# Mixed expert tiles in whole quarters of the hidden size instead of eighths, in a single-core attention + routed-FFN kernel

## Chip, cores and metric

The kernel runs on one core of a Trainium2 chip. The metric is the device time of one execution in microseconds (us); less is better. The kernel before was timed three times: 456.64 us median, 452.38 to 457.90.

## What is computed

The input is 2 x 1024 tokens of width 256. A cross-attention block with 16 heads runs first; after it every token is sent to one of 8 experts (the one with the largest router logit), each a gated feed-forward net of hidden size 1024. Cut to the part that the change touches:

```python
x = x + xcond(_layernorm(x), ctx, ctx, tau, delta, ...)         # attention
x2 = _layernorm(x)
top1 = argmax(softmax(x2 @ router_w + router_b))                # one expert per token
for i in range(8):
    h = x2 @ w1[i] + b1[i]                                      # 256 -> 2048
    a, g = split(h, 2)                                          # 1024 + 1024
    y = (a * sigmoid(g)) @ w2[i] + b2[i]                        # 1024 -> 256
    out = out + where(top1 == i, y, 0)
x = x + out
```

## The kernel before, in words

Attention, router and the ranking of tokens by expert fill the first 200 us; the change is in what follows, the expert stage.

**Tiles.** Tokens are sorted by expert into 19 tiles of 128: 16 "full" ones, whose tokens all have one expert, and 3 "mixed" ones (`MIXED_TILES`), which consist of four pieces of 32 tokens, each piece with an expert of its own. A gather by GpSimd (`gather`, L791) brings the rows of a tile into `slot_io`; TensorE turns the normalised half (`turn_in`, L1179), ScalarE copies it back (`copy_in`, L1413), GpSimd adds the second bias (`start_y`, L817 and L820).

**Quarters.** The hidden size 1024 is worked in four quarters of 256 hidden columns, because only the weights of two quarters for all experts fit on the chip (`w_sb`, two buffers). The first quarter is unrolled and includes the gathers; the other three run in one loop on each engine (`Fori`, L1270, L1473, L1911). SyncE loads the next quarter's weights meanwhile and counts `quarter_ready`.

**Items.** In a quarter the work is a list of items. A full tile is one item: ScalarE moves its up-weights to a fixed place (`move_w1`, L1418), TensorE multiplies them with the tile (`up_blocks`, L1185: 16 instructions of 128 columns into one bank of 512 columns), VectorE adds the bias (`bias`, L1851), ScalarE makes the gate (`gates`, L1434), VectorE multiplies (`gated`, L1863), TensorE multiplies down (`down`, L1233: 4 instructions of 256 columns), VectorE adds the result to the tile (`add_y`, L1889). A mixed tile takes two items ("tasks"), each an eighth of the hidden size: 256 columns up (`up`, L1214: 16 instructions, the four pieces in four 32-lane parts of the array), then bias (L1855), gate (L1436), multiply (L1866), a transpose on TensorE (`turn_u`, L1225), a copy (`copy_u`, L1874) and the product down (L1239: 8 instructions). The weights of piece 0 are read in place; those of pieces 1 to 3 are first copied into `w_piece`, by VectorE (L1880, L1881) and ScalarE (L1426, L1428), one copy for the up half and one for the down half. `w_piece` has two buffers, one for even and one for odd tasks (`task % KH`, and `KH` is 2).

**Order.** `items_of` (L105) writes out the list: `FIRST_ITEMS` for the first quarter, `LATER_ITEMS` for the other three. With F a full item and M a mixed one, a later quarter is 3F M 2F M 3F M 2F M 3F M 2F M 1F: 22 items. At step j TensorE does up of item j, down of item j-2, and the transpose of j-1. VectorE does bias(j), add_y(j-2), copy_u(j-1), gated(j), and the piece copies of a mixed item two steps ahead. ScalarE does move_w1(j+2), the piece copies three and two steps ahead, copy_in, gates(j).

**Ring.** Banks and intermediate buffers form a ring of three slots: item j uses slot `j % RING`. `slot_used` (L471) makes an engine wait until the item that had the slot before is done with it, `back` items earlier. Within a quarter `back` is 3. Across a quarter's end it follows from the length of the list: 22 items leave a remainder of 1, so item 0 has the slot of item 21, the item right before it.

**Row of biases.** Mixed items need a bias per lane: a table in DRAM, written by SyncE in four transfers (L667), from which GpSimd gathers 128 rows for each mixed item (`load_b1`, L804) into one of two `b1_lane` buffers. Each such gather waits until the bias of the mixed item two before is added. GpSimd's queue also holds the 19 stores of the result (L846), behind the last `load_b1`.

Of the kernel before, what the change touches and what calls it, by code (L numbers as in the profile page):

```python
# [77 lines left out]
UP_W = KD * 2 * P  # L78
BIAS_ROWS = QUARTERS * KH
# [37 lines left out]
LATER_ITEMS = items_of((3, 2, 3, 2, 3, 2, 1))  # L117
ITEMS = len(FIRST_ITEMS)
TASKS = MIXED_TILES * KH


def tile_of(item):
    return item[1] if item[0] == "full" else FULL_TILES + item[1] // KH
# [3 lines left out]


def item_at(n):

    return (FIRST_ITEMS if n < ITEMS else LATER_ITEMS)[n % ITEMS]

# [17 lines left out]
def constants():  # L150
# [21 lines left out]
        "bias_row": np.tile(EXPERTS * KH * (np.arange(BIAS_ROWS) // KH) + np.arange(BIAS_ROWS) % KH, (P, 1)),  # L172
# [16 lines left out]
def build(nc, x, ctx_t, tau, delta, wq, bq, wk, bk, wv, bv, wo, bo, rw, rb, weights, b1, b2, const, ones, minus_ones, out,  # L189
# [3 lines left out]
    with ctx:  # L193
# [12 lines left out]
        lane_row = sb("lane_row", [P, MIXED_TILES, BIAS_ROWS + 1], U32)  # L206
# [111 lines left out]
        lane_2f = sb("lane_2f", [P, MIXED_TILES], stack=early)  # L318
# [7 lines left out]
        w1_now = sb("w1_now", [P, RING, KD, 2 * HQ])  # L326
        w_piece = sb("w_piece", [P, 2, PIECES - 1, UP_W + DIM])
        hidden = sb("hidden", [P, RING, HIDDEN_BLOCKS, P])
        gate = sb("gate", [P, RING, KH, P])
        act_ut = sb("act_ut", [P, RING, KH, P])  # L330
        act_u = sb("act_u", [P, 2, P])
        b1_lane = sb("b1_lane", [P, 2, 2 * P])
# [5 lines left out]
        h_ps, y_ps, xin_ps = banks[0:3], banks[3:6], banks[6:8]  # L338
# [25 lines left out]
        b1_loaded = [sem(f"b1_loaded{n}") for n in range(2)]  # L364
# [122 lines left out]
        def w_piece_free(engine, q, task):  # L487

            if task >= 2:
                items = FIRST_ITEMS if isinstance(q, int) and q == 0 else LATER_ITEMS  # L490
                engine.wait_ge(y_ready, ITEMS * q + position_of(task - 2, items) + 1)
            elif not isinstance(q, int) or q > 0:
                engine.wait_ge(y_ready, ITEMS * q - ITEMS + position_of(TASKS + task - 2, LATER_ITEMS) + 1)

        def piece_number(task, at):
            return FULL_TILES + PIECES * (task // KH) + at

        def up_half(expert, h):
            return w_sb[:, bass.ds(expert, 1), 0:KD * 2 * HQ].rearrange("p o (g h n) -> p (o g) h n", h=KH, n=P)[:, :, h, :]

        def down_half(expert, h):
            at = KD * 2 * HQ + h * DIM
            return w_sb[:, bass.ds(expert, 1), at:at + DIM].rearrange("p o n -> p (o n)")

        b1_table = q_parts.rearrange("c d w s -> (c d w) s")[0:EXPERTS * BIAS_ROWS, :].bitcast(F32)
# [52 lines left out]
        def _(sp):  # L558
# [122 lines left out]
        def _(pool):  # L681
# [112 lines left out]
            def load_b1(q, task):  # L794

                n = TASKS * q + task
                if n >= 2:
                    before_last = n - 2
                    items = FIRST_ITEMS if before_last < TASKS else LATER_ITEMS
                    pool.wait_ge(biased, ITEMS * (before_last // TASKS) + position_of(before_last % TASKS, items) + 1)  # L800
                else:
                    pool.wait_ge(b1_stored, 16 * 2 * KH)
                at = KH * q + task % KH
# [1170 lines left out]
```

## Time and profile before

| what | us |
|---|---|
| median of three runs (lowest, highest) | 456.64 (452.38, 457.90) |
| the profiled execution's own time | 459.55 |
| its span, from the first to the last instruction | 457.7 |
| TensorE busy | 402.8 (88%) |
| VectorE busy | 275.9 (60%) |
| ScalarE busy | 234.9 (51%) |
| GpSimd busy | 122.4 (27%) |
| mean of one bias add L1851, gate L1434, gated L1863, add L1889 | 0.69, 0.42, 0.45, 0.42 |
| one gather L791, from issue to landing (median) | 4.0 |

Times in the trace count from the start of the span. "TensorE x16" in the chain of waits is a run of 16 instructions; each 32-bit product is two instructions on TensorE. "Busy" does not say that an engine bounds: what ends the waits of a stretch does. A releaser is the engine and line whose signal ended an idle time; "issue" is idle time for which no releaser shows.

### The profile page before, as it was taken

To read this page: it belongs to the slowest core of one execution; us is meant where nothing else is said; L and a number is where in the kernel's file an instruction comes from. 1 tells how busy PE (TensorE), PEld (TensorE's weight loads), DVE (VectorE), ACT (ScalarE), POOL (GpSimd) and SP (SyncE) were. 2 spreads that over 40 slices of the span, in tenths; PEclk is the share of its full clock that TensorE was granted. 3 is DMA by queue.
4 is the path that set the end of the run, shared out by engine and by line. 5 is a ranking of instruction groups with operands and counts; after the bars stand their busy time and mean duration, and the time that the engine had idled before them with its cause. 6 is when DMAs were issued, how large, how long until landed. Compare 5 with 4: busy or idle time off the path is not lost.

```text
span 457.7 us, 9283 instructions
## 1 busy us (share of the span) xinstructions
PE 402.8 (88%) x3021; PEld 291.0 (64%) x3021; DVE 275.9 (60%) x762; ACT 234.9 (51%) x444; POOL 122.4 (27%) x170
## 2 busy tenths in 40 slices
PE   6979897998997988849999999998999989995781
PEld 3545353565553457539887778787888878884550
DVE  3787866675677638714776465665566555663250
ACT  3217366564565562018677566564656645662230
POOL 5092550110110101088891101011001100017421
PEclk9879799997999999788999999999999999999596
DMA  7667590710013732257775139100490000003100
GB/s 225 148 158 148 122 254 4 163 48 27 25 66 105 296 116 94 97 173 254 265 251 155 23 135 398 57 14 23 171 395 18 13 23 11 11 11 103 69 23 34
DMA packets 26663, 54.08 MB, mean 118 GB/s; under 512 B 7042, under 2 KB 17286, under 8 KB 26502
## 3 DMA queue, kind: packets, MB, share of 16 engines
q1 hardware_dynamic: 21002, 41.48, 28.2%
q0 software_dynamic: 4112, 11.19, 8.6%
q10 hardware_dynamic: 1516, 0.99, 1.0%
q8 instruction: 18, 0.29, 0.3%
q14 instruction: 15, 0.12, 0.1%
HBM read 39.20 MB, written 7.01 MB: 101 GB/s over the span
## 4 chain that ended last, share of the span: by engine, by line
PE 74%; DVE 8%; issue 7%; ACT 3%; DMA 3%; SPq 1%; ACTq 1%; POOL 0%; DVEq 0%; POOLq 0%
PE bank L1185 26%; PE bank L1233 13%; PE bank L1214 5%; PE bank L968 3%; PE bank L978 3%; PE bank L1239 3%; PE bank L1053 3%; PE bank L917 3%; PE bank L880 3%; PE bank L956 2%; PE bank L1028 2%; DVE row_max L1587 2%; ACT probs L1338 1%; PE bank L1080 1%; PE bank L1179 1%
## 5 line engine op out<-in xcount | busy, mean ns | idle before, releaser
L1185 PE MATMUL bank<-slot_io,w_now 128*128 128x128 f32 x1024 | 130.3, 282 | 7.0 <-issue 5.7
L1185 PEld LDWEIGHTS bank<-slot_io,w_now 128*128 128x128 f32 x1024 | 125.7, 197 | 14.8 <-issue 9.7
L1418 ACT ACTIVATE w_now<-w_sb 128x1024 f32 x66 | 68.9, 1046 | 24.2 <-PE bank L1185 13.1
L1851 DVE TENSOR_TENSOR hidden<-bank,b_sb 128x512 f32<-128x512 f32 x64 | 44.2, 691 | 60.8 <-PE bank L1185 53.4
L1233 PE MATMUL bank<-w_sb,act_ut 128*128 x256 | 69.9, 397 | 1.9 <-issue 1.6
L1434 ACT ACTIVATE gate<-hidden 128x256 f32<-128x256 f32 x64 | 26.7, 417 | 77.7 <-DVE hidden L1851 76.1
L1587 DVE TENSOR_REDUCE row_max<-bank 128x3 f32<-128x462 f32 (+1 forms) x96 | 53.3, 580 | 20.6 <-PE bank L917 20.3
L804 POOL DMA_INDIRECT b_lane<-q_parts,lane_row x24 | 23.0, 958 | 153.8 <-DVE hidden L1855 152.5
L1338 ACT ACTIVATE probs<-bank 128x512 f32<-128x512 f32 x80 | 46.1, 598 | 28.4 <-PE bank L956 19.3
L1233 PEld LDWEIGHTS bank<-w_sb,act_ut 128*128 128x128 f32 x256 | 44.9, 195 | 14.4 <-issue 10.8
L1889 DVE TENSOR_TENSOR slot_io<-bank,slot_io 128x256 f32<-128x256 f32 x88 | 37.1, 421 | 18.5 <-PE bank L1233 12.9
L691 POOL TENSOR_SCALAR var<-mv 128x1 f32<-128x1 f32 (+2 forms) x18 | 4.1, 230 | 133.7 <-DVE mv L1624 103.9
L917 PE MATMUL bank<-k_stack,q_stack 99*128 99x154 bf16 x256 | 34.4, 247 | 4.6 <-DMA q_stack<-q_split 3.1
L917 PEld LDWEIGHTS bank<-k_stack,q_stack 99*128 99x128 bf16 x256 | 22.9, 105 | 24.3 <-issue 15.4
L1863 DVE TENSOR_TENSOR act_ut<-hidden,gate 128x256 f32<-128x256 f32 x64 | 28.5, 446 | 12.1 <-PE bank L1233 6.7
L1214 PE MATMUL bank<-w_sb,slot_io 128*32 x96 | 25.4, 388 | 5.0 <-issue 5.0
L1426 ACT ACTIVATE w_piece<-w_sb 128x512 f32 x48 | 29.4, 613 | 0.0
L1214 PE MATMUL bank<-w_piece,slot_io 128*32 128x256 f32 x288 | 27.0, 388 | 1.0 <-issue 1.0
L956 PE MATMUL bank<-q_stack,k_stack 102*128 102x512 bf16 x64 | 25.2, 400 | 0.1
L846 POOL DMA_INDIRECT out_dram<-slot_io,slot_row x19 | 19.0, 1001 | 18.8 <-DVE slot_io L1889 14.9
L791 POOL DMA_INDIRECT slot_io<-rows,slot_row x19 | 18.6, 978 | 17.0 <-DVE tile_expert L1798 13.4
L978 PE MATMUL bank<-probs,v_main 128*32 128x512 f32 x128 | 17.5, 623 | 5.4 <-ACT probs L1338 5.3
(190 smaller groups left out, 582.7 us busy)
## 6 DMA issues: line engine op xcount, KB each, us to landing
w_sb<-in_weights_dram SPq DMA_DIRECT2D x32, 768.0 KB, 6.3
q_stack<-q_split SPq DMA_DIRECT2D x18, 256.0 KB, 5.4
rows<-row_buf SPq DMA_DIRECT2D x17, 256.0 KB, 2.0
x_sb<-in_x_dram SPq DMA_DIRECT2D x4, 512.0 KB, 6.3
b_sb<-in_b_dram SPq DMA_DIRECT2D x1, 1024.0 KB, 5.0
k_stack<-k_split SPq DMA_DIRECT2D x12, 77.0 KB
q_stack<-q_split ACTq DMA_DIRECT2D x6, 128.0 KB, 3.4
q_stack<-q_split SPq DMA_DIRECT2D x6, 128.0 KB, 4.1
```

The lines of the kernel that those rows point to most:

```text
L917: ins = pe.matmul(score_bank(c, i)[:, CTX * n:CTX * (n + 1)], q_stack[0:STACK, stack_slot(c), at, P * t:P * (t + 1)], k_stack[0:STACK, c / ...
L956: ins = pe.matmul(st_ps[n % 2][:, :], k_stack[0:STACK_T, c // 2, stack_at(4 * g + j), 0:HEAD_ROWS], q_stack[0:STACK_T, stack_slot(c), stac ...
L978: pe.matmul(o_ps[group % 2][32 * j:32 * j + 32, :], v_main[:, c // 2, 4 * g + j, :], probs[:, (n + j) % PROBS, :], start=False, stop=True, ...
L1185: ins = pe.matmul(h_ps[j % RING][:, P * m:P * (m + 1)], w1_now[:, j % RING, k, P * m:P * (m + 1)], slot_io[:, tile, P * k:P * (k + 1)], st ...
L1214: ins = pe.matmul(h_ps[j % RING][lanes, 0:2 * P].rearrange("p (g n) -> p g n", n=P), slot_io[:, tile, P * k + PIECE * at:P * k + PIECE * ( ...
L1233: ins = pe.matmul(y_ps[j % RING][:, 0:DIM], act_ut[:, j % RING, k, :], down_half(buffer + experts[number], k), start=(k == 0), stop=(k == ...
L1338: act.activation(probs[:, n % PROBS, :], st_ps[n % 2][:, :], ACT.Exp, scale=SCALE).then_inc(probs_ready, 1)
L1418: act.activation(w1_now[:, j % RING, :, :].rearrange("p k n -> p (k n)"), w_sb[:, bass.ds(buffer + experts[number], 1), 0:KD * 2 * HQ].rea ...
L1426: act.activation(w_piece[:, task % KH, at - 1, 0:UP_W].rearrange("p (g n) -> p g n", n=P), up_half(expert, task % KH), ACT.Copy)
L1587: dve.tensor_reduce(row_max[:, c % 2, m, t, first:first + k], score_bank(c, i)[:, 0:k * CTX].rearrange("p (h s) -> p h s", s=CTX), AX_X, A ...
L1851: dve.tensor_tensor(hidden[:, j % RING, :, :], h_ps[j % RING][:, :].rearrange("p (m n) -> p m n", n=P), b1_now.to_broadcast([P, HIDDEN_BLO ...
L1889: dve.tensor_tensor(y, y_ps[j % RING][:, 0:DIM], y, ALU.add).then_inc(y_added, 1)
```

## The change

A mixed tile becomes one item per quarter instead of two: 512 columns up, like a full tile, two transposes, and a product down over two halves. The list of a later quarter becomes 4F M 5F M 5F M 2F, 19 items; that of the first 6F M 4F M 4F M 2F. `w_piece` has one buffer instead of two, with whole experts' quarters in it, and one copy per piece instead of two; `b1_lane` has one buffer; the table of biases is written by one transfer. The last item of a quarter gets a fourth ring slot, whose banks are those of the turned inputs (`xin_ps`). `slot_used` counts back to the item that had the same slot.

```diff
-UP_W = KD * 2 * P
+UP_W = KD * 2 * HQ
...
-        if n < MIXED_TILES * KH:
+        if n < MIXED_TILES:
...
-FIRST_ITEMS = items_of((5, 2, 2, 2, 2, 2, 1))
-LATER_ITEMS = items_of((3, 2, 3, 2, 3, 2, 1))
+FIRST_ITEMS = items_of((6, 4, 4, 2))
+LATER_ITEMS = items_of((4, 5, 5, 2))
...
+def ring(j):
+    return RING if j == ITEMS - 1 else j % RING
...
-        w1_now = sb("w1_now", [P, RING, KD, 2 * HQ])
-        w_piece = sb("w_piece", [P, 2, PIECES - 1, UP_W + DIM])
+        w1_now = sb("w1_now", [P, RING + 1, KD, 2 * HQ])
+        w_piece = sb("w_piece", [P, PIECES - 1, EXPERT_W])
...
-        h_ps, y_ps, xin_ps = banks[0:3], banks[3:6], banks[6:8]
+        h_ps, y_ps, xin_ps = banks[0:3] + banks[6:7], banks[3:6] + banks[7:8], banks[6:8]
...
-            if j < RING:
-                back = j + ITEMS - max(i for i in range(ITEMS) if i % RING == j)
-            else:
-                back = RING
+            back = next(d for d in range(1, ITEMS + 1) if ring((j - d) % ITEMS) == ring(j))
...
-            if task >= 2:
+            if task >= 1:
                 items = FIRST_ITEMS if isinstance(q, int) and q == 0 else LATER_ITEMS
-                engine.wait_ge(y_ready, ITEMS * q + position_of(task - 2, items) + 1)
+                engine.wait_ge(y_ready, ITEMS * q + position_of(task - 1, items) + 1)
...
-            for g in range(2):
-                for h in range(KH):
-                    sp.dma_start(b1_table[h::KH, P * g:P * (g + 1)], b1_rows[KH * g + h::2 * KH, :]).then_inc(b1_stored, 16)
+            sp.dma_start(b1_table.rearrange("r (m c) -> (r m) c", c=P), b1_rows[:, :]).then_inc(b1_stored, 16)
...
-                if n < 2:
-                    load_b1(0, n)
-                if 2 <= n < 2 + MIXED_TILES:
-                    load_b2(n - 2)
-                if n in (8, 12, 15):
-                    load_b1(0, {8: 2, 12: 3, 15: 4}[n])
-            load_b1(0, 5)
+                if n in (0, 5, 11):
+                    load_b1(0, (0, 5, 11).index(n))
+                if 1 <= n <= MIXED_TILES:
+                    load_b2(n - 1)
...
-                        ins = pe.matmul(h_ps[j % RING][lanes, 0:2 * P].rearrange("p (g n) -> p g n", n=P),
-                                        slot_io[:, tile, P * k + PIECE * at:P * k + PIECE * (at + 1)],
-                                        piece_up(number, at, buffer, k), start=(k == 0), stop=(k == KD - 1))
+                        ins = pe.matmul(h_ps[ring(j)][lanes, :], slot_io[:, tile, P * k + PIECE * at:P * k + PIECE * (at + 1)],
+                                        piece(number, at, buffer, 2 * HQ * k, 2 * HQ * (k + 1)),
+                                        start=(k == 0), stop=(k == KD - 1))
...
-                    for at in range(PIECES):
-                        lanes = slice(PIECE * at, PIECE * (at + 1))
-                        ins = pe.matmul(y_ps[j % RING][lanes, 0:DIM], act_ut[:, j % RING, 0, lanes],
-                                        piece_down(number, at, buffer), start=True, stop=True)
+                    for k in range(KH):
+                        for at in range(PIECES):
+                            lanes = slice(PIECE * at, PIECE * (at + 1))
+                            ins = pe.matmul(y_ps[ring(j)][lanes, 0:DIM], act_ut[:, ring(j), k, lanes],
+                                            piece(number, at, buffer, UP_W + DIM * k, UP_W + DIM * (k + 1)),
+                                            start=(k == 0), stop=(k == KH - 1))
...
-                act.activation(w_piece[:, task % KH, at - 1, 0:UP_W].rearrange("p (g n) -> p g n", n=P),
-                               up_half(expert, task % KH), ACT.Copy)
-                act.activation(w_piece[:, task % KH, at - 1, UP_W:], down_half(expert, task % KH), ACT.Copy).then_inc(w_by_act, 1)
+                act.activation(w_piece[:, at - 1, :], weights_of(buffer + experts[piece_number(task, at)], 0, EXPERT_W),
+                               ACT.Copy).then_inc(w_by_act, 1)
...
-                dve.tensor_copy(w_piece[:, task % KH, 0, 0:UP_W].rearrange("p (g n) -> p g n", n=P), up_half(expert, task % KH))
-                dve.tensor_copy(w_piece[:, task % KH, 0, UP_W:], down_half(expert, task % KH)).then_inc(w_by_dve, 1)
+                dve.tensor_copy(w_piece[:, 0, :], weights_of(buffer + experts[piece_number(task, 1)], 0, EXPERT_W)
+                                ).then_inc(w_by_dve, 1)
```

## Rows read from the trace of the kernel before

**Rows 1.** The page's part 4: the chain that ended last, by engine.
```profile
PE 74%; DVE 8%; issue 7%; ACT 3%; DMA 3%; SPq 1%; ACTq 1%; POOL 0%; DVEq 0%; POOLq 0%
```

**Rows 2.** Busy time by stretch, third quarter: PE, PEld, DVE, ACT, POOL, clock, DMA.
```profile
320.00:376.16 56.16, 54.53 (x470) 45.14 (x471) 33.83 (x85) 33.14 (x63) 5.67 (x6) 1.00 0.35 126
```

**Rows 3.** Chain of waits in the third quarter: start us, us, what.
```profile
328.50 1.00 PE bank L1214 x16
329.50 1.06 PE bank L1233 x4
330.56 1.78 PE bank L1185 x16
332.34 0.87 PE bank L1233 x4
333.32 1.79 PE bank L1185 x16
335.11 0.57 PE bank L1239 x8
335.67 0.86 PE bank L1214 x16
...
342.71 1.98 PE bank L1185 x16
```

**Rows 4.** Timeline where the third quarter begins: start us, us, engine, line, [idle before].
```profile
317.18 1.03 PE L1233 MATMUL bank<-w_sb,act_ut 128*128 x4
317.66 1.06 ACT L1418 ACTIVATE w_now<-w_sb 128x1024 f32 x1 [3.29 <-PE bank L1185]
...
319.17 0.69 DVE L1851 TENSOR_TENSOR hidden<-bank,b_sb 128x512 f32<-128x512 f32 x1
...
320.00 2.05 PE L1185 MATMUL bank<-slot_io,w_now 128*128 128x128 f32 x16 [0.31 <-DVE hidden L1851]
...
320.63 1.06 ACT L1418 ACTIVATE w_now<-w_sb 128x1024 f32 x1 [0.26 <-issue]
```

**Rows 5.** Chain of waits, the last items of the last quarter.
```profile
439.70 1.80 PE bank L1185 x16
...
445.78 2.02 PE bank L1233 x4
...
448.53 0.97 POOL out_dram L846
```

**Rows 6.** Busy instances by group, third quarter: copies on ScalarE and VectorE.
```profile
L1418 ACT ACTIVATE w_now<-w_sb 128x1024 f32 x16 | 16.7, 1043 | 3.6 <-PE bank L1185 3.3 <-issue 0.3
...
L1426 ACT ACTIVATE w_piece<-w_sb 128x512 f32 x12 | 7.4, 613 | 0.0
...
L1880 DVE COPY w_piece<-w_sb 128x512 f32 x6 | 2.5, 422 | 0.0
...
L1881 DVE COPY w_piece<-w_sb 128x256 f32 x6 | 1.7, 287 | 0.0
```

**Rows 7.** Chain of waits in the attention stage: four-part products of 512 columns.
```profile
92.90 0.86 PE bank L978 x8
```

**Rows 8.** Timeline of GpSimd in the first quarter: two gathers that follow each other.
```profile
220.01 0.97 POOL L791 DMA_INDIRECT slot_io<-rows,slot_row  x1 [0.16 <-issue]
...
221.90 0.96 POOL L791 DMA_INDIRECT slot_io<-rows,slot_row  x1 [0.16 <-issue]
```

**Rows 9.** Transfers by queue while the third quarter begins, 317 to 321 us: all there were.
```profile
q0 software_dynamic: 48, 0.13, 12.0%
```

**Rows 10.** Chain of waits: one place in the third quarter, then the same in the last.
```profile
367.44 1.79 PE bank L1185 x16
...
418.79 4.96 issue
...
435.42 1.79 PE bank L1185 x16
```

**Rows 11.** Timeline of GpSimd in the last quarter: one of 12 stores in a row.
```profile
413.26 0.98 POOL L846 DMA_INDIRECT out_dram<-slot_io,slot_row  x1 [0.30 <-issue]
```

More of the change, by code:

```diff
@@ L363, in build @@
         gathered = [sem(f"gathered{j}") for j in range(SLOT_TILES)]
-        b1_loaded = [sem(f"b1_loaded{n}") for n in range(2)]
+        b1_loaded = sem("b1_loaded")
         b2_loaded = [sem(f"b2_loaded{n}") for n in range(MIXED_TILES)]
@@ L830, in _ @@
                     gather(ARRIVALS[n + GATHERED_AHEAD])
[L831 to L837 removed]
+                if n in (0, 5, 11):
+                    load_b1(0, (0, 5, 11).index(n))
+                if 1 <= n <= MIXED_TILES:
+                    load_b2(n - 1)
             for q in range(1, QUARTERS):
[L839 removed]
+                for task in range(MIXED_TILES):
                     load_b1(q, task)
             for j in range(ITEMS):
[L842 to L847 removed]
+                tile = tile_of(LATER_ITEMS[j])
+                pool.wait_ge(y_added, ITEMS * (QUARTERS - 1) + j + 1)
+                pool.indirect_dma_start(out, bass.IndirectOffsetOnAxis(slot_row[:, 1, tile:tile + 1], 0),
+                                        slot_io[:, tile, DIM:2 * DIM], None).then_inc(s_out, 16)
             pool.wait_ge(s_out, 16 * SLOT_TILES)
@@ L1184, in up_blocks, with piece @@
                     for k in range(KD):
-                        ins = pe.matmul(h_ps[j % RING][:, P * m:P * (m + 1)], w1_now[:, j % RING, k, P * m:P * (m + 1)],
+                        ins = pe.matmul(h_ps[ring(j)][:, P * m:P * (m + 1)], w1_now[:, ring(j), k, P * m:P * (m + 1)],
                                         slot_io[:, tile, P * k:P * (k + 1)], start=(k == 0), stop=(k == KD - 1))
                 return ins
-            def piece_up(task, at, buffer, k):
+            def piece(task, at, buffer, first, last):
                 if at == 0:
-                    return up_half(buffer + experts[piece_number(task, 0)], task % KH)[:, 2 * k:2 * k + 2, :]
-                return w_piece[:, task % KH, at - 1, 2 * P * k:2 * P * (k + 1)].rearrange("p (g n) -> p g n", n=P)
-            def piece_down(task, at, buffer):
-                if at == 0:
-                    return down_half(buffer + experts[piece_number(task, 0)], task % KH)
-                return w_piece[:, task % KH, at - 1, UP_W:]
+                    return weights_of(buffer + experts[piece_number(task, 0)], first, last)
+                return w_piece[:, at - 1, first:last]
             def up(q, j, items, buffer):
@@ L1261, in _ @@
                     load_expert(FIRST_ITEMS[j + 1][1])
-                if j + 2 < ITEMS and FIRST_ITEMS[j + 2][0] == "mixed" and FIRST_ITEMS[j + 2][1] % KH == 0:
+                if j + 2 < ITEMS and FIRST_ITEMS[j + 2][0] == "mixed":
                     load_expert(piece_number(FIRST_ITEMS[j + 2][1], 0))
@@ L1424, in move_piece, with gates @@
                 w_piece_free(act, q, task)
-                expert = buffer + experts[piece_number(task, at)]
-                act.activation(w_piece[:, task % KH, at - 1, 0:UP_W].rearrange("p (g n) -> p g n", n=P),
-                               up_half(expert, task % KH), ACT.Copy)
-                act.activation(w_piece[:, task % KH, at - 1, UP_W:], down_half(expert, task % KH), ACT.Copy).then_inc(w_by_act, 1)
-            def gates(n, j, kind):
+                act.activation(w_piece[:, at - 1, :], weights_of(buffer + experts[piece_number(task, at)], 0, EXPERT_W),
+                               ACT.Copy).then_inc(w_by_act, 1)
+            def gates(n, j):
                 slot_used(u_ready, act, n, j)
                 act.wait_ge(biased, n + 1)
-                if kind == "full":
-                    act.activation(gate[:, j % RING, :, :], hidden[:, j % RING, KH:2 * KH, :], ACT.Sigmoid).then_inc(gate_ready, 1)
-                else:
-                    act.activation(gate[:, j % RING, 0, :], hidden[:, j % RING, 1, :], ACT.Sigmoid).then_inc(gate_ready, 1)
+                act.activation(gate[:, ring(j), :, :], hidden[:, ring(j), KH:2 * KH, :], ACT.Sigmoid).then_inc(gate_ready, 1)
             def load_expert(j):
```

119 lines of the change are left out of this document (52 added, 67 removed).

## The prediction

> **What bounds the kernel now.** I read the chain of waits first. TensorE has 74% of it [rows 1], so the question for each edit is whether it shortens TensorE's line of work or fills a gap in it. Next, the busy time by stretch. In a later quarter TensorE is busy 54.53 of 56.16 us at a granted clock of 1.00, while VectorE has 33.83 and ScalarE 33.14 [rows 2]: there is room on both, and almost none on TensorE. The change touches only this stage (the first quarter, three quarters in the loop, the tail).
>
> Then the chain inside a quarter, item by item [rows 3], which gives four prices:
> - A full item: 1.78 up and 0.87 down, 2.65 us.
> - A mixed item (an eighth): 0.86 up when another four-part product stands ahead of it, 1.00 when a full one does; so 0.14 for entering the four-part form. Its down in the chain is 0.57, which holds that 0.14, so 0.43 by itself.
> - Leaving the four-part form: the next product takes 1.06 instead of 0.87 (a down) or 1.98 instead of 1.78 (an up), about 0.19. One visit to the form thus costs 0.14 + 0.19 = 0.33.
> - A transpose: 0.11, the gap between the end of the down at 332.34 + 0.87 and the next up at 333.32.
>
> In the list 3F M 2F M 3F M 2F M 3F M 2F M 1F the visits are: six ups and six downs, of which three downs lead straight into the next mixed up (where two full items lie between), so 9. The sum is 16 x 2.65 + 6 x (0.86 + 0.43) + 6 x 0.11 + 9 x 0.33 = 42.40 + 7.74 + 0.66 + 2.97 = 53.77. The quarter takes 56.16. The 2.39 left lie at its end.
>
> What happens there is in the timeline [rows 4]. TensorE's last down before the end is over at 318.21, and the up of the new quarter's item 0 starts at 320.00. It waits for the bias add of item 21, because items 21 and 0 share a slot. That add is late (319.17) because of ScalarE's queue: at step 20 ScalarE first issues the weight copy for the next item 0, which must wait until TensorE is through with item 21 (3.29 us idle, start 317.66, 1.06 long), and the gate of item 20 stands behind it; VectorE in turn has the multiply of item 20 ahead of the bias add of item 21. The gap is 1.79 with one transpose in it; the rest of the 2.39 is the late start of the items that follow. The profile shows the same shape at all three quarter ends.
>
> **The change, part by part.**
>
> *Products.* A mixed tile needs 16 up instructions of 512 columns instead of 2 x 16 of 256, 16 down instead of 2 x 8, and two transposes either way. Columns streamed are equal, so only a fixed cost per instruction could go. The trace has this shape elsewhere: 8 four-part products of 512 columns take 0.86 us [rows 7], so 16 take 1.72, just twice today's 0.86. I take 0 for it.
>
> *Visits.* With 4F M 5F M 5F M 2F no mixed down meets a mixed up: 6 visits instead of 9. That is 3 x 0.33 = 0.99 less for each later quarter, 2.97 in all. The first quarter has 6 visits before (two full items lie between all its mixed ones) and 6 after: nothing.
>
> *Quarter ends.* Item 0 gets the slot of item 15 of the quarter before, four items back; item 1 that of 16, item 2 that of 17; item 18 has the fourth slot alone. All three waits are over four items ahead, the weight copy of the next item 0 no longer waits for the item being multiplied, and the gate is free. The 2.39 goes at three ends: 7.17. What is late next? The turn of the loop itself: register work and a branch on every engine, hidden today behind the wait for the bias. The trace does not show its cost on TensorE. Bounds: nothing, if the queue runs ahead, and 2.39, if something else fills the whole gap. The nearest row is ScalarE's first copy after its own turn, 0.26 idle with no releaser [rows 4]. I take 0.26, 0.78 for three.
>
> The Trainium skill (Runtime: NRT & Kernel Launch, section on instruction fetch mechanics) says that a taken branch to code outside the pages an engine holds must wait for a transfer of that page. By it each turn would show a stall; the first rival below has what that is worth. The trace speaks against it here: at this turn the only traffic was GpSimd's gather queue [rows 9], no instruction queue.
>
> *Tail.* Today the last up ends at 441.5 (439.70 + 1.80) and the last store starts at 448.53: 7.05, with the same queue stall as at a quarter's end; the last product down then takes 2.02 instead of 0.87, half the speed, after TensorE has waited [rows 5]. After the change, from the end T of the last up: mixed down 1.00, leaving 0.19, down of item 17 0.87, so T + 2.06. The chain for item 18 (bias 0.69, gate 0.42, an add of 0.42 that waits for the mixed down, multiply 0.42 to 0.45) is through at about T + 1.9, so its down ends at T + 2.9 and its add at T + 3.4. The last three stores follow each other on GpSimd at 0.97 + 0.30 = 1.27 [rows 11]: the first at about T + 1.75, the last at T + 4.3. Gain 7.05 - 4.3, about 2.7. Its ends: 0 (a stall at half speed stays) and 3.4 (no queueing of stores).
>
> *Piece copies.* One copy of 1536 columns takes on ScalarE 1.043 + 0.430 = 1.47 (the step from 512 to 1024 columns is 0.430), on VectorE 0.422 + 2 x 0.27 = 0.96 (0.135 for 256 columns) [rows 6]. Less work in all than the two copies each of two tasks, and neither engine bounds. But with one buffer a copy waits for the down of the mixed item before. In a later quarter five full items lie between; the copy three items ahead is issued one item after that down is queued, behind a weight copy of 1.04, and the wait has ended by then. In the first quarter only four lie between: ScalarE waits there about 2 us in its queue, with a copy of a turned input and a gate behind it. Followed item by item, its second copy and VectorE's copy end 0.1 to 0.2 after TensorE could start the mixed up, at two places. I take 0.4 for both; 0 and 1.5 are the ends (a whole copy late at one of them).
>
> *GpSimd's queue.* 12 gathers of biases instead of 24. In the first quarter the second now stands after the sixth tile and waits for the bias of the first mixed item; behind it are the start of tile 16 and the gathers of seven tiles. Released at the bias, the first of these gathers is issued about 3 us later and lands 4.0 after that (the page's median), some 7 us, while TensorE turns that tile four items (over 10 us) later. Then one gather each 1.9 us [rows 8] against 2.65 or more per item. Cost 0; if the cover were gone, some 2 us. The table's one transfer instead of four: SyncE is not waited for there. Cost 0.
>
> *Not touched.* The last quarter holds a loss of another kind: what is 4.96 of "issue" on TensorE and slow going after it, while GpSimd stores results one after the other [rows 10, 11]. The same item starts at 435.42 instead of 367.44 + 56.16 = 423.60, so 11.8 us are lost. VectorE and TensorE both start late with no releaser to see. After the change the stores are released by the second mixed item (step 10 of 19) instead of the fourth (step 13 of 22), with 9 stores due instead of 10: the same burst. I leave its 11.8 in.
>
> **The sum.** 7.17 + 2.97 + 2.7 - 0.78 - 0.4 = 11.66 less. On the profiled execution's own 459.55 (span 457.7 and 1.85 around it) that is 447.9. The profiled execution lies 2.9 above the median of 456.64; taken from the median, 445.0. A measurement of this kernel tells about 2%, 9.1 us, from no change: the limit is 447.5.
>
> **Rivals.**
>
> 1. *The turn of the loop takes the place of the wait* (by a branch's cost, a fetch of code, or another engine's first instruction). Price: 7.17 - 0.78 = 6.39 of the gain stay away, gain 5.27, 451.4. For: nothing in the trace shows TensorE's turn uncovered. Against: ScalarE's 0.26, and no instruction traffic at the turn. This is also what the skill's rule on branches would give. Chance 0.20.
>
> 2. *The stall among the stores goes away*, since the order of stores against items shifts. Price: 11.8 more, 433.2. For: no cause is seen, so it may be a matter of phase. Against: the burst is as long as before. Chance 0.09.
>
> 3. *The single piece buffer puts the copies on the path.* Place: ScalarE's queue three items ahead of each mixed item. Price: if all copies (2 x 1.47 + 0.96 = 3.9) lay open at the 11 mixed items that follow another, 43 us, so 488. It decides at 11.66 / 11 = 1.06 us open per mixed item; from there the kernel is no faster, and at 1.9 it is 2% slower. For: in the first quarter the slack is about nothing. Against: in the loop it is some 3 us. Chance 0.05.
>
> 4. *The change does little else than said*, but the visits and the tail give nothing: 7.17 - 0.78 - 0.4 = 6.0, 450.6. Chance 0.06.
>
> **How the numbers follow.** Forecast 445.0, chance 0.60. Its own range is 441 to 449: the turn at 0 to 1.3, the tail at 1 to 3.4, the first quarter at 0 to 1.5, and runs of before that differ by 5.5 us. The range 440 to 453 takes in rivals 1 and 4 and leaves out 2 and 3 and the forecast's edges. Below 447.5 lie about 0.51 of the forecast's 0.60 and rival 2: 0.60. Rivals 1 and 4, the rest of the forecast, and the mild part of rival 3 are within 2%: 0.37. Slower by over 2%: 0.03.
>
> **What would show it.** Right: loop quarters of 53.1 us (56.16 - 2.39 - 0.99 + 0.26) in the busy time by stretch; ups of mixed items of 1.7 in the chain; ScalarE's idle of 3.29 ahead of the weight copy at a quarter's end gone; the first up of a quarter within 0.5 of the work before it; last store 4.3 after the last up. Wrong: a gap of over 1 us at the turn (rival 1); last quarter no longer than the others (rival 2); mixed ups that wait for `w_piece` copies inside the loop (rival 3); an up of a mixed item well over 1.72, which would undo the equal price of the products.

## The result and the profile after

The kernel after takes 441.38 us (median of ten runs, 436.37 to 444.34), the kernel before beside it 456.59 (ten runs, 452.38 to 458.87). The ratio is 0.9635, 95% interval 0.9582 to 0.9689: 16.7 us less, with 14.2 to 19.1 as the interval's ends. (Ratios compare the fast runs of both kernels alone; the two medians over all runs differ by 15.2.) The forecast was 11.66 less (a ratio of 0.974), so the kernel is faster as forecast, and by more: the forecast's size lies outside the interval. Taken on the 456.64 that the prediction started from, the ratio gives 440.0, the lower edge of its 440 to 453.

The profiled execution took 437.88 (span 436.1). The attention stage, the same code in all kernels here, ends anywhere from 186.5 to 194.7 us in the 14 profiles of this study (the granted clock of the first 180 us is 0.97 in the earliest, spread_first, and 0.92 in the latest, gather_3); so profiles are compared from GpSimd's first gather on. From there to the end of the span it is 264.1 us before (193.6 to 457.7), 263.9 in a second profile of before, and 247.7 after (188.4 to 436.1): 16.4 less, which agrees with the ratio.

Part 4 of the page after, by engine, answers to [rows 1]: still TensorE.
```profile
PE 73%; DVE 7%; issue 6%; ACT 5%; DMA 3%; ACTq 1%; SPq 1%; POOL 1%; DVEq 0%; POOLq 0%
```
Busy time by stretch after, third and last quarter, each from the up of its item 0 to 52.80 later (the length of the third; columns as in [rows 2]):
```profile
309.35:362.15 52.80, 52.80 (x423) 43.74 (x423) 32.12 (x63) 31.42 (x42) 2.84 (x3) 1.00 0.35 134
362.15:414.95 52.80, 48.15 (x346) 40.47 (x346) 26.39 (x52) 27.10 (x35) 15.22 (x15) 0.90 0.12 41
```
In the third, as in the second, TensorE is busy all the time: 52.80 of 52.80, where [rows 2] had 54.53 of 56.16. The last one holds a hole, and GpSimd is five times as busy there (15.22): the stores.

The chain of waits after, where the third quarter begins and around its first mixed item, answers to [rows 3 and 4]:
```profile
308.35 1.00 PE bank L1220 x16
309.35 1.98 PE bank L1168 x16
311.33 0.86 PE bank L1213 x4
...
320.15 1.85 PE bank L1192 x16
322.00 1.06 PE bank L1213 x4
...
325.93 1.79 PE bank L1168 x16
327.72 1.00 PE bank L1220 x16
328.72 1.98 PE bank L1168 x16
```
The loop turns at 309.35: the mixed down of the old quarter ends and the up of the new item 0 starts in the same hundredth. A mixed up (L1192) takes 1.85 with the 0.14 of entering the form, so 1.71; a mixed down (L1220) 1.00; the product behind is an up of 1.98 or a down of 1.06. ScalarE at the same place, in the timeline after:
```profile
309.23 0.42 ACT L1413 ACTIVATE gate<-hidden 128x256 f32<-128x256 f32 x1 [1.51 <-DVE hidden L1827]
309.76 1.06 ACT L1400 ACTIVATE w_now<-w_sb 128x1024 f32 x1
```
A weight copy for the new quarter follows the gate ahead of it with no idle time of note, where [rows 4] had 3.29.

The groups of copies after, third quarter, answer to [rows 6]:
```profile
L1400 ACT ACTIVATE w_now<-w_sb 128x1024 f32 x16 | 16.7, 1044 | 0.1
L1407 ACT ACTIVATE w_piece<-w_sb 128x1536 f32 x6 | 8.8, 1468 | 0.0
...
L1856 DVE COPY w_piece<-w_sb 128x1536 f32 x3 | 2.9, 955 | 0.0
```
One piece copy costs 1.468 on ScalarE and 0.955 on VectorE (worked out ahead: 1.47 and 0.96), and none of them waits in the loop.

The tail in the chain after answers to [rows 5]:
```profile
421.72 1.79 PE bank L1168 x16
423.51 1.04 PE bank L1220 x16
...
427.82 0.97 POOL out_dram L829
```
The last up ends at 423.51, the last store starts 4.31 later (before 7.05, forecast 4.3).

Where the time went, by stretch:

| stretch | before | after | less | forecast |
|---|---|---|---|---|
| first quarter, up of its item 0 to up of the next item 0 | 60.45 | 58.38 | 2.07 | 1.02 |
| second and third quarter | 112.33 | 105.60 | 6.73 | 6.24 |
| last quarter, up of item 0 to end of the last up | 65.32 | 61.36 | 3.96 | 1.70 |
| to the start of the last store | 7.05 | 4.31 | 2.74 | 2.7 |
| to the end of the span | 9.17 | 8.28 | 0.89 | 0 |
| sum | 254.32 | 237.93 | 16.39 | 11.66 |

(The forecast column is the prediction's terms put where they fall. A quarter end's 2.39 is a gap of 1.79 - 0.11 = 1.68 ahead of item 0 and 0.71 behind it: 1.68 - 0.26 - 0.4 for the first quarter, 2 x (2.39 + 0.99 - 0.26) for the next two, 0.71 + 0.99 for the last.) The largest excess is in the last quarter, 2.26, and that quarter holds the loss among the stores, which the prediction left as it was. This is what most experiments went to.

The place of that loss after, in the chain of waits, answers to [rows 10]:
```profile
398.24 1.98 PE bank L1168 x16
400.22 0.22 PE bank L1213
400.44 0.06 issue
400.50 0.38 PE bank L1213
400.87 0.35 issue
...
404.07 0.83 PE bank L1168 x3
404.90 1.28 issue
...
409.75 0.58 PE bank L1168 x2
410.33 1.71 PE bank L1213 x4
412.05 3.03 PE bank L1168 x16
```
The same stretch in the timeline after: the gather of biases at the head of the row, its first and last store (it has ten, 1.27 apart), and the instructions with which VectorE and ScalarE go on.
```profile
392.64 0.95 POOL L793 DMA_INDIRECT b_lane<-q_parts,lane_row  x1 [15.75 <-DVE hidden L1831]
393.90 1.00 POOL L829 DMA_INDIRECT out_dram<-slot_io,slot_row  x1 [0.31 <-issue]
...
405.42 0.97 POOL L829 DMA_INDIRECT out_dram<-slot_io,slot_row  x1 [0.30 <-issue]
...
406.92 0.42 DVE L1865 TENSOR_TENSOR slot_io<-bank,slot_io 128x256 f32<-128x256 f32 x1 [7.72 <-remote]
407.02 1.48 ACT L1407 ACTIVATE w_piece<-w_sb 128x1536 f32 x1 [6.42 <-remote]
```
One up of 16 instructions, with no wait between them in the code, takes from 401.93 to 410.33 instead of 1.79; VectorE and ScalarE stand idle for 7.72 and 6.42, with a releaser that the profile can only call remote; both go on half a us after the row of stores has ended (405.42 + 0.97 = 406.39), and TensorE's last hole ends at 409.75. Not all of the loss is holes: from 406.39 to 412.05 the granted clock is 0.50, the lower of its two levels (1.2 GHz), after a stretch in which TensorE was busy for 3.25 of 6.17 (400.22 to 406.39, clock 0.83), and the down and the up behind the holes take 1.71 and 3.03 instead of 0.87 and 1.79, 2.08 more. The mixed ups of the last quarter lie 26.27 apart over this place (389.67 to 415.94) instead of 16.72: 9.55 are lost, where [rows 10] gave 11.8.

### The profile page after: what moved, and what is told of

It reads as the page before. It is cut to its first block, busy times and chain, and to the rows that moved or that the text cites. A ratio compares the mean times of both kernels' runs of the same rounds, so it can differ in the third digit from the quotient of the medians.

```text
span 436.1 us, 8479 instructions
## 1 busy us (share of the span) xinstructions
PE 390.9 (90%) x2829; PEld 281.7 (65%) x2829; DVE 266.6 (61%) x678; ACT 227.4 (52%) x360; POOL 111.3 (26%) x158
## 4 chain that ended last, share of the span: by engine, by line
PE 73%; DVE 7%; issue 6%; ACT 5%; DMA 3%; ACTq 1%; SPq 1%; POOL 1%; DVEq 0%; POOLq 0%
PE bank L1168 26%; PE bank L1213 12%; PE bank L1192 5%; PE bank L951 4%; PE bank L961 3%; PE bank L1036 3%; PE bank L1220 3%; PE bank L900 3%; PE bank L863 3%; PE bank L939 2%; ACT probs L1320 2%; PE bank L1011 2%; DVE row_max L1563 2%; DMA delta_sb<-in_delta_dram 1%; PE bank L839 1%
## 5 line engine op out<-in xcount | busy, mean ns | idle before, releaser
L1168 PEld LDWEIGHTS bank<-slot_io,w_now 128*128 128x128 f32 x1024 | 127.3, 197 | 17.8 <-issue 15.5
L1413 ACT ACTIVATE gate<-hidden 128x256 f32<-128x256 f32 x76 | 31.6, 415 | 74.7 <-DVE hidden L1827 62.0
L1213 PE MATMUL bank<-w_sb,act_ut 128*128 x256 | 68.2, 388 | 0.4 <-issue 0.3
L793 POOL DMA_INDIRECT b_lane<-q_parts,lane_row x12 | 11.4, 949 | 151.4 <-DVE hidden L1831 151.1
L1865 DVE TENSOR_TENSOR slot_io<-bank,slot_io 128x256 f32<-128x256 f32 x76 | 32.2, 424 | 18.7 <-remote 7.7
L1407 ACT ACTIVATE w_piece<-w_sb 128x1536 f32 x24 | 35.3, 1470 | 10.2 <-remote 6.4
L900 PE MATMUL bank<-k_stack,q_stack 99*128 99x154 bf16 x256 | 33.2, 240 | 4.1 <-DMA q_stack<-q_split 2.9
L1192 PE MATMUL bank<-w_sb,slot_io 128*32 x48 | 22.8, 598 | 1.0 <-DVE w_piece L1856 1.0
L781 POOL DMA_INDIRECT slot_io<-rows,slot_row x19 | 19.1, 1008 | 16.1 <-DVE tile_expert L1774 12.5
L1192 PE MATMUL bank<-w_piece,slot_io 128*32 128x512 f32 x144 | 23.0, 598 | 0.0
```

The source lines that it names most:

```text
L900: ins = pe.matmul(score_bank(c, i)[:, CTX * n:CTX * (n + 1)], q_stack[0:STACK, stack_slot(c), at, P * t:P * (t + 1)], k_stack[0:STACK, c / ...
L1168: ins = pe.matmul(h_ps[ring(j)][:, P * m:P * (m + 1)], w1_now[:, ring(j), k, P * m:P * (m + 1)], slot_io[:, tile, P * k:P * (k + 1)], star ...
L1192: ins = pe.matmul(h_ps[ring(j)][lanes, :], slot_io[:, tile, P * k + PIECE * at:P * k + PIECE * (at + 1)], piece(number, at, buffer, 2 * HQ ...
L1213: ins = pe.matmul(y_ps[ring(j)][:, 0:DIM], act_ut[:, ring(j), k, :], weights_of(buffer + experts[number], UP_W + DIM * k, UP_W + DIM * (k ...
L1407: act.activation(w_piece[:, at - 1, :], weights_of(buffer + experts[piece_number(task, at)], 0, EXPERT_W), ACT.Copy).then_inc(w_by_act, 1)
L1413: act.activation(gate[:, ring(j), :, :], hidden[:, ring(j), KH:2 * KH, :], ACT.Sigmoid).then_inc(gate_ready, 1)
```

## The experiments

Times are medians of four to ten runs, ratios are against the kernel before on the same chip, and "first gather to end" is taken from the profiles, as above.

**1. The slot alone, and everything but the slot.** ring_only is the kernel before with the fourth slot; no_fourth is the kernel after without it. before_again is the kernel before once more, for a second profile.
```diff
 # ring_only, on the kernel before (not shown: every "j % RING" becomes ring(j); hidden, gate and act_ut get RING + 1 slots too)
+def ring(j):
+    return RING if j == ITEMS - 1 else j % RING
-        w1_now = sb("w1_now", [P, RING, KD, 2 * HQ])
+        w1_now = sb("w1_now", [P, RING + 1, KD, 2 * HQ])
-        h_ps, y_ps, xin_ps = banks[0:3], banks[3:6], banks[6:8]
+        h_ps, y_ps, xin_ps = banks[0:3] + banks[6:7], banks[3:6] + banks[7:8], banks[6:8]
 # no_fourth, on the kernel after
-    return RING if j == ITEMS - 1 else j % RING
+    return j % RING
```


> The kernel before once more, for a second profile of it. If the 5.2 us by which its expert stage began later than in the changed kernel (203.4 against 198.2) is a matter of that one execution, the stage begins at 198 to 201 here. If it belongs to the kernel, it begins at 203 again. Quarters in the loop must be 56.2 each. The loss among the stores was 11.8; if it is a fixed price of the burst it is 11 to 12 again, if it varies with the phase of stores against items anything from 5 to 12.

> Kernel before, eighths kept, with the fourth ring slot for the last item of a quarter. My theory (the wait at the quarter's end is the largest term, 2.39 each): loop quarters of 53.8, last store 4 to 5 after the last up, 9 to 10 us less than before, about 447. Rival (whole quarters are what pays, the slot little): 1 to 3 us less, about 455.

> Changed kernel without the fourth slot, so that item 0 of a quarter has the slot of item 18, one item back. My theory: the wait comes back, loop quarters of 55.0 to 55.3 (52.8 and about 2.4), the tail 2 to 3 longer, 9 to 10 us over the changed kernel, about 450. Rival (whole quarters are what pays): within 3 us of the changed kernel, about 443.

Measured: before_again 454.58 (one run); its first up starts at 198.6, so the late start of before was that execution's, and it has the same row of twelve stores and the same loss of 11.8. ring_only 448.70, ratio 0.9751 (0.9641 to 0.9861); no_fourth 450.13, ratio 0.9864 (0.9787 to 0.9940). From first gather to end: 254.3 and 257.0, against 264.0 of before and 247.7 of after. So the slot is worth 9.7 on the kernel before and 9.3 on the kernel after, the rest of the change 6.6 to 7.0; no term is worth more in company than alone. A quarter of no_fourth takes 55.1, 2.3 more than with the slot. ring_only's quarter in the loop is 53.84, 2.32 less than 56.16, and its end in the chain is closed:
```profile
315.96 1.79 PE bank L1187 x16
317.75 0.57 PE bank L1241 x8
```
The rows are the new quarter's first up and the mixed down of the old one: nothing lies between them or before them. The prediction's price of a quarter without its end was 53.77.

**2. The loss among the stores: rows of stores cut.** In the kernel after, the stores stand in line behind the last gather of biases, that of the last quarter's third mixed item, which waits for the bias of the second. spread_stores puts nine stores ahead of that gather; store_dose puts three there; before_spread cuts the row of the kernel before in four.
```diff
+STORED_BEFORE = 9
...
             for q in range(1, QUARTERS):
                 for task in range(MIXED_TILES):
+                    if q == QUARTERS - 1 and task == MIXED_TILES - 1:
+                        for j in range(STORED_BEFORE):
+                            store(j)
                     load_b1(q, task)
-            for j in range(ITEMS):
+            for j in range(STORED_BEFORE, ITEMS):
+                store(j)
...
 # store_dose
+STORED_BEFORE = 3
...
 # before_spread, on the kernel before
+            due_stores, stored = {3: 5, 4: 9, 5: 12}, 0
...
```


> Changed kernel; in the last quarter GpSimd stores items 0 to 8 before it gathers the biases of the last mixed item, so that each store waits for its own item and no dozen of them comes in one row. If the row of stores is what holds up the other engines: the last quarter is as long as the others (52.8), 8 to 10 us less than the changed kernel, about 431. If the loss belongs to the last quarter for another reason, or to stores as such: no less than 3 us of it goes, 438 or more.

> Kernel before, eighths and three ring slots kept; in the last quarter GpSimd stores the items that are done ahead of the bias gathers of the mixed items 4, 5 and 6, so that no row of a dozen stores forms. If the row of stores is the cause of the loss, it goes here as well, all 11.8 of it: about 446, and the last quarter's items are 56.2 apart from those of the third. If the two kernels' losses have different causes: some of it stays, over 450.

> The kernel after, with three of the last quarter's stores put ahead of the second mixed item's gather of biases instead of none (nine in spread_stores). At the release of that gather some six stores are due at once, so the unbroken row is about seven long instead of ten or more. Theory (the loss grows with the length of the row, about 1.9 us for each store past some five): 2 to 5 us of the 9.6 stay, the time is 5 to 7 below the kernel after, about 433 to 435 us. Rival (all or nothing: any row of stores at that place sets off the same stall): 8 to 10 us stay, about 439 to 440. Other rival (only rows of ten or more do): nothing stays, about 430, as in spread_stores.

Measured: spread_stores 429.81, ratio 0.9379 (0.9290 to 0.9468); before_spread 445.59, ratio 0.9811 (0.9755 to 0.9868); store_dose 434.31, ratio 0.9488 (0.9412 to 0.9564). The chain of spread_stores over the place of the loss has no hole, and its mixed ups stay 16.72 apart (395.34 to 412.06):
```profile
395.34 1.85 PE bank L1199 x16
397.20 1.06 PE bank L1220 x4
...
412.06 1.85 PE bank L1199 x16
```
In store_dose the hole is there, and short. Its chain of waits:
```profile
402.61 1.98 PE bank L1175 x16
404.59 0.65 PE bank L1220 x3
405.24 0.29 issue
405.53 0.47 PE bank L1220
...
407.56 0.82 issue
408.38 1.89 PE bank L1175 x10
```
Its timeline, GpSimd's row and where VectorE goes on:
```profile
397.01 0.98 POOL L794 DMA_INDIRECT b_lane<-q_parts,lane_row  x1 [11.88 <-DVE hidden L1838]
398.30 0.98 POOL L827 DMA_INDIRECT out_dram<-slot_io,slot_row  x1 [0.30 <-issue]
...
405.97 0.97 POOL L827 DMA_INDIRECT out_dram<-slot_io,slot_row  x1 [0.30 <-issue]
...
408.44 0.42 DVE L1872 TENSOR_TENSOR slot_io<-bank,slot_io 128x256 f32<-128x256 f32 x1 [4.93 <-remote]
```
The rows of GpSimd's transfers that follow each other within 0.45 us, by profile (the gather of biases at the head counts as one):

| profile | transfers in the row | head to its last end | first hole on TensorE after the head | lost |
|---|---|---|---|---|
| before | 13 | 410.70 to 426.99 | 8.1 | 11.8 |
| after | 11 | 392.64 to 406.39 | 7.8 | 9.55 |
| store_dose | 8 | 397.01 to 406.94 | 8.2 | 4.07 |
| spread_stores | 5 | 381.62 to 387.72 | none | 0 |
| before_spread | at most 4 | 384.24 to 389.25 | none | 0.3 at most |

(The loss of store_dose: its mixed ups at 394.04 and 414.83 are 20.79 apart, less 16.72.) The hole opens 8 us after the head and closes behind the row's end. Between eight and eleven transfers 1.83 are lost for each ((9.55 - 4.07) / 3), for the last two of before 1.1. The length doesn't set it to the tenth: rows of eleven lose from 7.95 (first_order) to 9.87 (no_fourth), and a row of nine in close_mixed, below, loses 7.24 (its mixed ups are 21.00 apart instead of 13.76), but none as much as those with thirteen. So the loss follows the length of the unbroken row in both kernels, and not a phase of stores against items. All-or-nothing, and a loss for rows of ten and more only, both fall with store_dose. The medians go the same way: 429.81, 434.31 and 441.38 with rows of five, eight and eleven. Some 1.8 of its 4.07 is the clock, as 2.08 was in the kernel after: the granted clock is 0.57 from 408.38 to 411.98, and the down behind the holes takes 1.71 again. And a row of five is not free of it: VectorE waits for something remote there too, 0.74 in spread_stores and 3.6 in spread_first and start_order (below); TensorE's items lose nothing in the first and 0.5 in the other two.

**3. A short break instead of other work.** breath puts a one-column memset on GpSimd after each store and each of the first six gathers.
```diff
                                         slot_io[:, tile, DIM:2 * DIM], None).then_inc(s_out, 16)
+                pool.memset(breath[:, j:j + 1], 0.0)
...
```


> Changed kernel with a memset of one column on GpSimd after each store and after each of the first six gathers; the stores still come in one row. If indirect transfers hold up the other engines' signals only while they follow each other with nothing of GpSimd's own between them, the loss of the last quarter (9.6) and the 5.3 of delay at the start of the stage shrink to under 3 each: about 430. If what counts is their rate (1.27 each, hardly changed by a small memset), both stay within 1 us of the changed kernel's.

Measured: 444.52, ratio 0.9692 (0.9636 to 0.9748), the kernel after or a little more. Its mixed ups over the place lie 24.99 apart (391.66 to 416.65), so 8.27 stay lost; the row goes on from 394.63 to 408.49. At the start of the stage, where six gathers stand in a row (experiment 6), its first up comes 12.8 after the first gather, against 9.7 in the kernel after: nothing is gained there either. A memset of 0.12 between two transfers doesn't break the row; the waits for items did.

**4. The single piece buffer with mixed items close.** close_mixed is the kernel after with three full items between the mixed ones of a later quarter.
```diff
-LATER_ITEMS = items_of((4, 5, 5, 2))
+LATER_ITEMS = items_of((4, 3, 3, 6))
...
```


> Changed kernel with the mixed items of a later quarter only three full items apart (4F M 3F M 3F M 6F). The single piece buffer then makes ScalarE wait, with a gate behind it, for the down of the mixed item before. By a count along the queues the up of the second and third mixed item starts 2 to 3 late: 12 to 18 us more over three quarters than the changed kernel, about 455, loop quarters of 57 to 59. If the copies hide all the same (the third rival's mechanism has no price): within 2 us of the changed kernel.

Measured: 457.57, ratio 0.9979 (0.9918 to 1.0040); first gather to end 264.2, so 16.5 above the kernel after: about the whole gain. Of these, 2.3 lie ahead of the stage's first up (12.0 after the first gather instead of 9.7), where the edit changes nothing; 14.2 lie behind it. The second quarter is 57.50 instead of 52.80 (the third 59.18, with a mixed up of 3.61 that took 1.92 in the second). TensorE's waits in the second quarter (what it waited for, us, times, longest):
```profile
PE bank L1192 <- DVE w_piece L1856: 2.8, 2, 1.4
PE bank L1213 <- DVE act_ut L1839: 1.2, 2, 0.6
```
4.0 of the 4.70 are these two: the copies, and a multiply that comes late behind them. Rival 3's mechanism is real and is held off only by the five full items between.

**5. The first quarter's order.** first_order is the kernel after with five full items between the mixed ones of the first quarter too.
```diff
-FIRST_ITEMS = items_of((6, 4, 4, 2))
+FIRST_ITEMS = items_of((5, 5, 5, 1))
...
```


> Changed kernel with the first quarter as 5F M 5F M 5F M 1F, so that five full items lie between mixed ones there too. If the single buffer costs what the changed kernel's profile shows (its second and third mixed up of the first quarter start late, 0.5 to 1 each, behind VectorE's copy): the first quarter goes from 58.4 to 57.2 to 57.7, about 1 us less. If those gaps are of another kind (turned inputs): no change.

(The loop's first steps take the items that a quarter leaves over from the later list, so in this kernel the product down of the last mixed item of the first quarter is done as a full one's; that changes part of what is computed and saves some 0.3.) Measured: 437.66, ratio 0.9574 (0.9473 to 0.9675). Its first quarter takes 57.27 instead of 58.38. What it mends is in TensorE's waits of the kernel after, first quarter:
```profile
PE bank L1192 <- DVE w_piece L1856: 1.0, 2, 0.7
```
The two places where the prediction put 0.4 for the single buffer thus cost 1.0; 0.3 of it is left in first_order. From first gather to end first_order takes 242.7, 4.9 less than the kernel after. The rest of that lies mostly elsewhere: 1.6 in the loss among the stores, 7.95 here, and 2.0 at the start, where its row of gathers is one shorter (next experiment).

**6. The start: a row of gathers.** Ahead of the first item GpSimd issues six gathers in a row, and ScalarE's first copy of a turned input comes late. The timeline after, ScalarE:
```profile
197.73 0.39 ACT L1395 ACTIVATE slot_io<-bank 128x256 f32<-128x256 f32 x1 [7.28 <-remote]
```
TensorE had begun that input's turn at 191.9, 5.8 earlier. gather_3 issues three gathers ahead instead of six (and lets the first gather of biases wait for the routing of the mixed tiles); spread_first is spread_stores with a first quarter of 4F M 5F M 5F M 2F, by which the fifth gather must wait for the routing of the mixed tiles; start_order is spread_first with three gathers ahead, then two at a time until it has caught up, with the gathers of biases a little later.
```diff
 # gather_3, on the kernel after
-GATHERED_AHEAD = 6
+GATHERED_AHEAD = 3
 # spread_first, on spread_stores
-FIRST_ITEMS = items_of((6, 4, 4, 2))
+FIRST_ITEMS = items_of((4, 5, 5, 2))
 # start_order, on spread_first
-GATHERED_AHEAD = 6
+GATHERED_AHEAD = 3
...
+                for _ in range(2 if n in (0, 1, 4) else 1):
...
```


> Changed kernel with three gathers ahead instead of six at the start of the expert stage, so that GpSimd adds a bias after the third. In every profile so far ScalarE's first copy of a turned input starts 5.3 after TensorE has turned it, at the end of the row of gathers. If a row of indirect transfers on GpSimd holds up the other engines' signals, that copy comes 2 to 4 earlier after the first gather, and the stage is 1 to 4 shorter, 438 to 440. If the copy waits for something else: the same delay, and no gain.

> Spread stores, and the first quarter in the order of the later ones (4F M 5F M 5F M 2F), so that five full items lie between its mixed ones. If the single buffer costs about 1 us in the first quarter of the changed kernel, that quarter goes from 58.4 to 57.4 and the time from 429.8 to about 429. If a mixed item so early finds its copies late, the first quarter gets longer than 58.4 and the time goes over 430.

> As spread_first, with three gathers in a row instead of six at the start of the stage, and then two after the first, second and fifth bias add, and the bias gathers later. If the row of gathers is what delays ScalarE's first copy, the first up starts 4 to 5 earlier after the first gather, as with three gathers ahead, and the extra gathers keep the tiles coming: 3 to 5 us less than spread_first, about 425. If the gathers come late all the same, TensorE waits for them later and nothing is gained.

Measured: gather_3 446.61, ratio 0.9790 (0.9701 to 0.9881): worse than the kernel after. Its first up starts 4.9 after the first gather instead of 9.7, and TensorE pays it back later:
```profile
PE bank L1163 <- DMA slot_io<-rows,slot_row: 8.2, 4, 3.6
```
These are waits for tiles that are now gathered too late. spread_first 423.46, ratio 0.9237 (0.9180 to 0.9294), the shortest time of this study; start_order 425.20, ratio 0.9271 (0.9216 to 0.9327), which is the same within the intervals and not the 3 to 5 less that were expected (from first gather to end 232.8 against 234.6). spread_first's first quarter is 57.7, near the 57.4 expected; the start, on which the expectation of 429 did not count, gives 3.4 more. spread_first starts its first up 6.4 after the first gather; there the row breaks after four gathers, and ScalarE goes on before the fifth is issued:
```profile
192.96 0.94 POOL L782 DMA_INDIRECT slot_io<-rows,slot_row  x1 [1.52 <-DVE slot_row L1774]
```
```profile
192.43 0.38 ACT L1402 ACTIVATE slot_io<-bank 128x256 f32<-128x256 f32 x1 [3.90 <-remote]
```
The first fence is the fifth gather in GpSimd's timeline, the second that copy in ScalarE's. The start thus shows what the stores show, with shorter rows. From the first gather to the first up it takes 4.9 and 5.0 with three gathers in the row (gather_3, start_order), 6.4 with four (spread_first), 7.7 with five (first_order), and 9.7 to 12.8 with six. In before_spread the row breaks for 0.98 after five, and it takes 9.2.

## Why the prediction was right and where it was wrong

*Quarter ends*: right. ring_only's quarter is 53.84 against 53.77, the wait for the weight copy is gone, and taking the slot out of the kernel after gives back 9.3. The end of the first quarter was worth a little more: in ring_only the first quarter takes 58.58 instead of 60.45, 1.87 less, where gap less turn was put at 1.68 - 0.26 = 1.42.

*Turn of the loop*: 0.26 was too much. The second and third quarter take 52.80, and the prediction's price without a turn is 53.77 - 0.99 = 52.78. Three turns give 0.78 back, and rival 1 is out. At the turn after, no queue moves anything between 307 and 311 us, not even the one of [rows 9]. The Trainium skill (Runtime: NRT & Kernel Launch, section on instruction fetch mechanics) makes a taken branch wait when its target lies outside the pages that the engine holds; no row here shows which pages these were, and a stall of that kind doesn't show.

*Visits and products*: right in the loop. 6 x 0.33 stand in 52.78, the mixed up is 1.71 against 1.72. In the first quarter the 6 visits before and after stand too. What the sum left out there is work: the stretch of the table ends with the up of the next item 0, and ahead of that lie 15 full downs and 5 downs of eighths before, 14 full downs and 3 whole mixed ones after. That is 0.87 - 0.43 = 0.44 less, and the tail, priced by itself from the last up on, holds it instead.

*Tail*: right, 2.74 against 2.7.

*Single piece buffer*: cover in the loop as said (no wait there), and lost with three items between, as close_mixed shows. In the first quarter 1.0 instead of 0.4, inside its ends of 0 and 1.5. With the turn, the end and the work on the other side of the cut, the first quarter's excess of 1.05 comes to 0.26 + 0.19 + 0.44 - 0.6 = 0.29 (0.19 is 1.87 - 1.68); 0.76 stays without a name. Profiles with the same first quarter have it at 58.2 to 58.8.

*Loss among the stores*: this is the step that failed. "9 stores due instead of 10: the same burst. I leave its 11.8 in." The prediction put the change's effect on this loss at nothing. The row after has ten stores and a head, where the one before has twelve and a head, and the loss follows the row's length: 9.55, so 2.26 of the 4.73 that the forecast is short by (in other profiles with the same row the loss is 7.95 to 9.87, so the share is known to a us or two). The count in the prediction was of stores due at the release, and it left out that those of the items done meanwhile join the row; and it took the burst's loss as a thing that is either there or not. Rival 2, that the stall goes away by a matter of phase, is wrong too: cutting the row takes it away in either kernel.

*The end of the span*: 0.89 that no term had. From the start of the last store to the end it is 9.2 to 9.3 in all profiles of kernels with eighths and 8.2 to 8.3 in all with whole quarters, whatever else differs. No run was made on that, and the cause is open.

So the forecast's 11.66 is short by 0.78 (turns) + 2.26 (stores) + 0.79 (the rest of the first quarter, 1.05 - 0.26) + 0.89 (end) = 4.72 of the 4.73. Inside that, two misses work against each other: the turns cost 0.78 less than forecast, the single buffer's copies 0.6 more.

## What to carry to other kernels

When a profile shows a loss beside a burst on another engine, count the burst's length, and forecast the loss as a function of it; a change that moves the release of the burst changes the loss. Cutting a row of GpSimd's indirect transfers by work that is waited for anyway cost nothing here, and was worth 9 to 12 us in either kernel, as much as the slot, which was the larger part of the change. Part of such a loss can be TensorE at its lower clock behind the holes: read the granted clock there before all of it is put down to the stall. A buffer less is free only while the items between its users cover the copy: price the order next to it too.

## What the hardware showed that was not expected

A row of GpSimd's indirect transfers, one each 1.27 us, holds up the other engines: five in the row cost 0 to 0.5 us, nine 7.2, and eight, eleven and thirteen 4.1, 8 to 10 and 11.8. In the three long rows of the table TensorE's first hole comes 7.8 to 8.2 us after the row's head. In the kernel after, TensorE's instructions then go in ones to fours with up to 1.3 between them, and VectorE and ScalarE wait 7.7 and 6.4 us for something remote until the row is over. GpSimd's own pace doesn't change. At the start a row of four to six gathers is enough to make ScalarE late, so no fixed number of transfers can be given. The Trainium skill (SBUF — State Buffer, section on who interferes with whom) has one point of contention between engines there, the port pair that VectorE and GpSimd share as an exclusive lock. That alone doesn't fit these rows, since TensorE and ScalarE are held up as well, and TensorE within a product whose instructions wait for nothing between them. A fetch of instructions doesn't show either: the two instruction queues of the trace (q8, q14) move nothing from 309 to 412 us, and in the row only GpSimd's own queue (q0) does. Which path it is, no row shows; it stays open.
